# Queries and keys as float16 high and low parts, scores as three products, gate product amid the fourth expert's second layer

**Trace summary.** The page is one execution under the profiler, slowest core; times in us unless marked ns, Lnnn a source line. Parts: engine busy times, 40 slices in busy tenths (PEclk is TensorE's granted clock), DMA queues, the critical chain, the costliest instruction groups (busy, mean ns, idle before and its releaser), DMA issues.

```text
span 4675.7 us, 176556 instructions
## 1 busy us (share of the span) xinstructions
PE 4522.9 (97%) x68740; PEld 3569.3 (76%) x68740; DVE 3589.0 (77%) x9395; ACT 3003.3 (64%) x6016; POOL 1745.6 (37%) x1932
## 2 busy tenths in 40 slices
PE   6999999999999999999999999999999999999998
PEld 4777777777777777777777777777777777777776
DVE  7777777777777777777777777777777777777775
ACT  4666666666666666666666666666666666666665
POOL 2333333333333333333333333433333333333333
PEclk9999999999999999999999999999999999999999
DMA  1111111111111111111111111111111111111110
GB/s 45 34 28 28 27 34 28 29 27 34 28 29 27 34 28 29 27 34 28 29 27 34 27 29 27 33 27 29 28 33 27 29 28 33 28 29 28 33 28 15
DMA packets 233551, 137.53 MB, mean 29 GB/s; under 512 B 183502, under 2 KB 233425, under 8 KB 233522
## 3 DMA queue, kind: packets, MB, share of 16 engines
q1 hardware_dynamic: 230760, 135.70, 12.3%
q10 hardware_dynamic: 2762, 1.42, 0.1%
HBM read 40.66 MB, written 19.27 MB: 13 GB/s over the span
## 4 chain that ended last, share of the span: by engine, by line
PE 92%; ACT 4%; issue 2%; DVE 1%; ACTq 0%; POOL 0%; DMA 0%; POOLq 0%; DVEq 0%
PE mm L384 25%; PE mm L499 23%; PE ps_s L426 12%; PE mm L453 9%; PE mm L437 9%; PE mm L463 6%; PE mm L411 4%; PE mm L495 2%; PE mm L395 2%; ACT probT L646 1%; ACT vd L646 1%; PE mm L474 1%; ACT q L646 1%; DVE prob L817 0%; DVE prob L838 0%
## 5 line engine op out<-in xcount | busy, mean ns | idle before, releaser
L499 PE MATMUL mm<-w2s,hT 128*64 128x96 f32 x21504 | 1221.6, 249 | 0.0
L1077 POOL TENSOR_TENSOR weighted<-yb,gate 128x384 f32<-128x384 f32 x512 | 443.1, 865 | 2078.8 <-ACT yb L646 2078.8
L499 PEld LDWEIGHTS mm<-w2s,hT 128*64 128x64 f32 x21504 | 1116.3, 137 | 0.0
L704 ACT ACTIVATE hT<-mm,drop 128x392 f32<-128x392 f32 x1536 | 772.4, 594 | 107.7 <-PE mm L384 106.0
L646 ACT ACTIVATE yb<-mm 128x384 f32<-128x384 f32 x512 | 251.9, 492 | 795.1 <-PE mm L499 795.1
L817 DVE SCALAR_TENSOR_TENSOR prob<-ps_s,score_scale,bias 128x392 f32<-128x392 f32 (+1 forms) x1024 | 487.2, 517 | 311.7 <-PE ps_s L426 311.7
L646 ACT ACTIVATE vd<-mm 64x384 f32<-64x384 f32 x1024 | 496.7, 485 | 352.5 <-PE mm L411 343.4
L426 PE MATMUL ps_s<-kd,q 128*64 128x196 f32 x6144 | 639.2, 337 | 3.4 <-DVE prob L817 3.4
L1081 POOL TENSOR_TENSOR acc<-acc,weighted 128x384 f32<-128x384 f32 x512 | 613.9, 1199 | 40.2
L646 ACT ACTIVATE probT<-mm 128x392 f32<-128x392 f32 (+1 forms) x1024 | 369.6, 413 | 282.1 <-PE mm L437 281.9
L426 PEld LDWEIGHTS ps_s<-kd,q 128*64 128x64 f32 x6144 | 419.0, 135 | 145.7 <-issue 62.8
(11 more groups left out here) (137 smaller groups left out, 7883.0 us busy)
## 6 DMA issues: line engine op xcount, KB each, us to landing
kd<-k SPq DMA_DIRECT2D x512, 147.0 KB, 2.9
x_in<-in_x SPq DMA_DIRECT2D x384, 42.0 KB
xr<-in_x SPq DMA_DIRECT2D x384, 42.0 KB
out<-acc SPq DMA_DIRECT2D x384, 42.0 KB
x_in<-in_x SPq DMA_DIRECT2D x128, 21.0 KB
xr<-in_x SPq DMA_DIRECT2D x128, 21.0 KB
out<-acc SPq DMA_DIRECT2D x128, 21.0 KB
w1s<-in_w ACTq DMA_DIRECT2D x1, 576.0 KB
```

Source lines behind the costliest of these rows:

```text
L499: ins = nc.tensor.matmul(ps_h[SLOT * odd:SLOT * odd + SLOT, t * C:(t + 1) * C], hT[:, e * EC + j, at:at + SLOT], w2s[:, e * EC + j, :], st ...
L704: done(u, f"up{n}", nc.scalar.activation(hT[:, n, 0:T], ps[:, 0:T], ACT.Gelu, scale=drop[:, 1:2]))
L1077: nc.gpsimd.tensor_tensor(weighted[:, :, :], yb[e % 2][:, :, :], gate[:, :, e:e + 1].broadcast_to([128, TILES, C]), ALU.mult).then_inc(wei ...
```

**Starting point.**

| What | Value |
|---|---|
| time, median of 3 (lowest to highest) | 4682.99 us (4677.52 to 4683.45) |
| profiled execution: own time, span | 4677.52 us, 4675.7 us |
| busy: PE, DVE, ACT, POOL | 97%, 77%, 64%, 37% |
| granted TensorE clock | 0.999 |
| one turn, from 2300.47 to 2336.70 us: span; busy PE, DVE | 36.23 us; 35.45, 28.12 us |
| score products (L426), all: count, busy, mean | x6144, 639.2 us, 337 ns |
| second norm's multiply `that<-that,rs`, 128x384: mean | 995 ns |
| first norm's multiply `xhat<-xhat,rs`, 128x384: mean | 557 ns |
| chain that ended last: PE, ACT, DVE | 92%, 4%, 1% |
| keys to kd (L310): DMAs, KB each, issue to landing | x512, 147.0 KB, 2.9 us |

**Reference program.**

```python
def block(x):
    x = x + attention(_ln_c(x), w_qkv, pos_emb, w_out, b_out)
    t = tokens(x)
    return t + moe(_ln_t(t), gate_w, gate_b, w1, b1, w2, b2)

def attention(x, ...):
    x = jnp.roll(x, shift=(-3, -3), axis=(1, 2))
    q, k, v = (win(p) for p in jnp.split(x @ w_qkv.T, 3, axis=-1))   # (16, 12, 64 windows, 49, 32)
    dots = jnp.einsum('bhwid,bhwjd->bhwij', q, k) * scale
    dots = dots + pos_emb[rel[:, :, 0], rel[:, :, 1]] + mask
    out = jnp.einsum('bhwij,bhwjd->bhwid', jax.nn.softmax(dots), v)
    return jnp.roll(unwin(out) @ w_out.T + b_out, shift=(3, 3), axis=(1, 2))

def moe(x, ...):
    probs = jax.nn.softmax(x @ gate_w + gate_b)
    masked = probs * top2_mask(probs)
    masked = masked / (masked.sum(-1, keepdims=True) + 1e-09)
    h = gelu(jnp.einsum('bsd,edh->ebsh', x, w1) + b1)
    y = jnp.einsum('ebsh,ehd->ebsd', h, w2) + b2
    return jnp.einsum('bse,ebsd->bsd', masked, y)
```

**Patch.** Queries and keys are scaled by 0.25 and kept as float16 high and low parts. ACT writes the high part from PSUM, as it wrote the float32 one; a new DVE instruction for each of the six chunks of a turn, `kq_low`, writes the low part and hands back the PSUM bank. The scores are high-high, high-low and low-high products summed in PSUM, and score_scale makes up for the 0.25. The keys' DMAs carry both parts, the same bytes in runs of half the length. The gate product moves from ahead of the fourth expert's second layer into its middle, the query product q2 goes ahead of the transpose T2, and DVE's order is rearranged: `centre`, `normalise` and `tT_low` of the second norm come later. The diff, with the lines that only declare or pass on cut:

```diff
...
@@ -69,7 +70,7 @@
 VALUES = [f"v{n}" for n in range(PAIRS)]
 UPS = [f"up{n}" for n in range(UP)]
 PREP = ["T1", "k0", "k1", "k2", "q0", "v0", "q1", "q2", "v1", "v2", "v3"]
-FRONT = ["y", "T1", "k0", "k1", "k2", "q0", "v0", "q1", "T2", "q2", "v1", "v2", "gate", "v3"]
+FRONT = ["y", "T1", "k0", "k1", "k2", "q0", "v0", "q1", "q2", "T2", "v1", "gate", "v2", "v3"]
 TAIL = UPS
 FRONT_LAST = ["y", "T2", "gate"]
 FIRST_TURN = -2
@@ -186,9 +187,9 @@
         rs1, rs2 = sb("rs1", [128, TILES]), sb("rs2", [128, TILES])
         xhat = sb("xhat", [128, TILES, C])
         xT = [sb(f"xT_{n}", [C, TW], F16) for n in ("high", "low")]
-        q = sb("q", [128, CHUNKS, TW])
-        k = sb("k", [128, CHUNKS, T])
-        kd = sb("kd", [128, CHUNKS, HC, T])
+        q = sb("q", [128, 2, CHUNKS, TW], F16)
+        k = sb("k", [128, 2, CHUNKS, T], F16)
+        kd = sb("kd", [128, 2, CHUNKS, HC, T], F16)
         vd = sb("vd", [128, NW, HP, 2 * D])
         prob = [sb(f"prob{n}", [128, HEADS, SLOT]) for n in range(PAIRS)]
         probT = [sb(f"probT{n}", [128, HP, 2, N]) for n in range(2)]
...
@@ -307,7 +309,8 @@
             def spread_keys():
                 for h in range(HC):
                     r = slice(h * D, h * D + D)
-                    sp.dma_start(kd[r, :, h, :], k[r, :, :]).then_inc(kd_done, 16)
+                    sp.dma_start(kd[r, :, :, h, :].rearrange("p n c t -> p (n c) t"),
+                                 k[r, :, :, :].rearrange("p n c t -> p (n c) t")).then_inc(kd_done, 16)
 
             def move(pairs, done, inwards):
                 for tile, dram in pairs:
@@ -420,11 +423,12 @@
                 if not (isinstance(i, int) and i == 0 and p == 0):
                     pe.wait_ge(logits_done, i * PAIRS + p)
                 for c in range(CHUNKS):
-                    for w2 in range(2):
-                        w = 2 * p + w2
-                        o = ps_s[c // 2][SLOT * w2:SLOT * w2 + SLOT, (c % 2) * HC * N:(c % 2 + 1) * HC * N]
-                        ins = nc.tensor.matmul(o, q[:, c, w * N:w * N + SLOT], kd[:, c, :, w * N:w * N + N],
-                                               start=True, stop=True)
+                    for n, (a, b) in enumerate(((0, 0), (0, 1), (1, 0))):
+                        for w2 in range(2):
+                            w = 2 * p + w2
+                            o = ps_s[c // 2][SLOT * w2:SLOT * w2 + SLOT, (c % 2) * HC * N:(c % 2 + 1) * HC * N]
+                            ins = nc.tensor.matmul(o, q[:, a, c, w * N:w * N + SLOT],
+                                                   kd[:, b, c, :, w * N:w * N + N], start=n == 0, stop=n == 2)
                 ins.then_inc(scores_done, 1)
 
             def turn_probs(made, i, p):
...
@@ -549,9 +555,9 @@
                 u, made = Uses(d), Uses(d, 1)
                 up, attended, prepared = valid(d + 1), valid(d + 2), valid(d + 3)
 
-                def down(e):
+                def down(e, tiles=range(TILES)):
                     if valid(d):
-                        ffn_down(made, d, e)
+                        ffn_down(made, d, e, tiles)
 
                 if up:
                     out_project(u, d + 1)
@@ -579,19 +585,19 @@
                 if attended:
                     turn_probs(made, d + 2, 2)
                 if prepared:
-                    queries(u, (1,))
+                    queries(u, (1, 2))
+                if attended:
+                    attend(made, d + 2, 2)
                 if up:
                     second_norm(u, d + 1)
                 if prepared:
-                    queries(u, (2,))
-                if attended:
-                    attend(made, d + 2, 2)
-                if prepared:
                     values(u, 1)
+                down(3, (0, 1))
+                if up:
+                    gate_scores(u)
+                if prepared:
                     values(u, 2)
-                if up:
-                    gate_scores(u)
-                down(3)
+                down(3, (2, 3))
                 if attended:
                     turn_probs(made, d + 2, 3)
                 if prepared:
@@ -655,7 +661,7 @@
             def chunk_copies(u, name, dst, chunks):
                 for c in chunks:
                     ps = full(u, f"{name}{c}")
-                    done(u, f"{name}{c}", copy(dst[:, c, 0:T], ps[:, 0:T]))
+                    nc.scalar.activation(dst[:, 0, c, 0:T], ps[:, 0:T], ACT.Copy, scale=DIM).then_inc(kq_high, 1)
 
             def values_copy(u, n, s):
                 ps = full(u, f"v{n}")
@@ -749,11 +755,10 @@
                 if attended:
                     probT_copy(d + 2, 2)
                 if prepared:
-                    chunk_copies(u, "q", q, (1,))
+                    chunk_copies(u, "q", q, (1, 2))
                 if up:
                     tT_copy(u)
                 if prepared:
-                    chunk_copies(u, "q", q, (2,))
                     values_copy(u, 1, d + 3)
                     values_copy(u, 2, d + 3)
                 if up:
@@ -873,6 +878,14 @@
                 dve.wait_ge(high_done, s + 1)
                 nc.vector.tensor_tensor(dst, src, high, ALU.subtract).then_inc(mm_read[u.bank(name)], 1)
 
+            def kq_low(u, s, name, dst, chunks, at):
+
+                for n, c in enumerate(chunks):
+                    dve.wait_ge(kq_high, s * 2 * CHUNKS + at + n + 1)
+                    nc.vector.scalar_tensor_tensor(dst[:, 1, c, 0:T], mm[u.bank(f"{name}{c}")][:, 0:T], DIM,
+                                                   dst[:, 0, c, 0:T], ALU.mult, ALU.subtract).then_inc(
+                        mm_read[u.bank(f"{name}{c}")], 1)
+
             def xT_low(u, s):
                 low_halves(u, "T1", xT_view(1), rolled_view(mm[u.bank("T1")]), xT_view(0), xT_high, s)
 
...
@@ -985,6 +999,8 @@
             u = Uses(FIRST_TURN, 1)
             dve.wait_ge(mm_filled[u.bank("T1")], 1)
             xT_low(u, 0)
+            kq_low(u, 0, "k", k, (0, 1, 2), 0)
+            kq_low(u, 0, "q", q, (0, 1, 2), 3)
             dve.wait_ge(turned_pos, 1)
             nc.vector.tensor_copy(posrT[:, :], ps_o[0:N, 0:128]).then_inc(mirror_step, 1)
             halve(1)
@@ -1014,28 +1030,37 @@
                     probabilities(d + 2, 1)
                 if attended:
                     logits(d + 2, 3)
+                if prepared:
+                    kq_low(u, d + 3, "k", k, (0, 1), 0)
+                if attended:
+                    outputs_copy(d + 2, 0)
                 if up:
                     tile_stats(x1, st2, stats2)
-                if attended:
-                    outputs_copy(d + 2, 0)
+                if prepared:
+                    kq_low(u, d + 3, "k", k, (2,), 2)
+                    kq_low(u, d + 3, "q", q, (0,), 3)
                 if up:
                     aggregate(st2, mv2, stats2, mean2, d + 1)
-                    centre(that, x1, mv2, mean2, centred2, d + 1)
                 if attended:
                     probabilities(d + 2, 2)
                     outputs_copy(d + 2, 1)
                 if up:
+                    centre(that, x1, mv2, mean2, centred2, d + 1)
+                if prepared:
+                    kq_low(u, d + 3, "q", q, (1, 2), 4)
+                if up:
                     normalise(that, rs2, rstd2, centred2, that_done, d + 1)
                 if attended:
                     probabilities(d + 2, 3)
-                if up:
-                    tT_low(u, d + 1)
                 if valid(d + 4):
                     dve.wait_ge(x_loaded, (d + 5) * 4 * 16)
                     norm_stats(x_in, st1, mv1, stats1, mean1, d + 4)
+                if attended:
+                    outputs_copy(d + 2, 2)
+                if up:
+                    tT_low(u, d + 1)
+                if valid(d + 4):
                     centre(xhat, x_in, mv1, mean1, centred1, d + 4)
-                if attended:
-                    outputs_copy(d + 2, 2)
                 if up:
                     gate_logits(u, d + 1)
                     gate_ranks(d + 1)
```

More of the change, by code:

```diff
@@ L55 @@
 LIFT = 2.0 ** 9
+DIM = 0.25
 EXPONENT = 0x7F800000
@@ L226, in metaformer_block @@
         xT_high = sem("xT_high")
+        kq_high = sem("kq_high")
         tT_high = sem("tT_high")
@@ L483, in ffn_up, with ffn_down @@
                                                 lambda h: tT[h][:, 0:T]))
[L485 to L493, removed]
+            def ffn_down(made, s, e, tiles=range(TILES)):
+                if tiles[0] == 0:
+                    if e == 0:
+                        tail_over(made, BANK_H)
+                    copied(pe, made, UPS[(e + 1) * EC - 1])
+                    if not (first(s) and e == 0):
+                        pe.wait_ge(yb_done, s * E + e)
+                    if first(s) and e == 0:
+                        pe.wait_ge(b2_step, 5)
+                for t in tiles:
                     for odd, at in halves(t):
@@ L501, in ffn_down @@
                                                    start=False, stop=(j == EC - 1))
```

(35 more changed lines are left out.)

**Predicted.** PE was taken to bound the kernel, busy 35.45 of a turn's 36.23 us. Of 2.3 us a turn saved, 1.2 would stay after a new gate wait, 150 us in all, giving 4525 us, range 4415 to 4610.

**Outcome.** Run time went up by 5.8%.

The changed kernel took 4954.14 us (median of 4 runs, 4952.5 to 4955.71) against 4682.65 us before: ratio 1.058, 95% interval 1.0567 to 1.0592. That is 271 us more, where 158 us less had been forecast. The profiled execution's span is 4950.7 us against 4675.7, with the granted TensorE clock at 0.999 in both.

The account below looks back on a forecast made before the run.

Parts of the forecast that it names:

- two old waits: PE's waits for the copies of v1 (0.57 us a turn) and q1 (0.18 us), both forecast to go.
- The gate's move: Gate product on PE: its 0.57 us a turn wait for v1's copy was forecast to go.
- The low parts: On DVE ahead of tT_low: six new instructions at 0.48 us, 2.9 us a turn, in an engine busy 28.12 of 36.23.
- The wait at the gate product: On PE: a new wait of about 1.4 us for tT_low, replacing that for v1's copy; next scores start about unchanged.
- The scores' saving: On PE: nine float16 products, 0.76 us, replace a pair's 1.15 us; 0.39 us less four times, 1.56 us a turn.
- the forecast's first sum: Whole kernel, nothing given back: scores and both waits save 2.3 us a turn, 295 us, to about 4390.
- The slow case: DVE's six low parts stretched 0.44 us beside POOL, 2.6 us into the gate's wait: about 4850 us; slower by over 0.2%: 0.04.

**Why the prediction was wrong.**

**The direction.** Forecast was 4525 us (4415 to 4610) and 0.94 for faster; measured was 4954, 5.8% slower. The main cause is the order in which DVE and ACT take their work around the second norm and the gate, once the low parts of queries and keys stand in it, and not the amount of that work. Three moves of existing instructions, with all low parts and float16 products kept, took the kernel from 4954.14 over 4817.17 and 4732.58 to 4673.36 us: 281 us, the whole loss of 271 and a little more. In size they are the gate's exponential behind v2's copy on ACT (137 us), the low part of T2 behind the first norm's statistics and an output copy (85 us), and the second norm's multiply behind the low parts of q1 and q2 (59 us). Each is what its move gave back on top of the ones before. The new order alone, without float16 scores and low parts, took 4678.19 us and lost nothing, so the loss takes both. In PE's time: its work fell by 54 us and two old waits of 96 us went, and four new waits of 425 us came.

**The gate's move was taken for a pure gain; this is the step that failed most.** The forecast struck out the gate product's wait of 0.57 us a turn and asked nothing about what follows the product. The way goes on to DVE, to ACT for an exponential, and back to DVE, which in its order takes the next strip's logits behind the gate. ACT's order was left as it was, with v2's copy ahead of the exponential, while PE's order had put v2's product behind the gate product. So the exponential came after a product and a copy that it doesn't need, DVE was idle for 1.49 us, and PE waited 0.75 and 0.35 us a turn (96.3 and 45.1 us over 128) at the output copy and at the logits. With the new order alone on the kernel before, two such waits gave back what the order had won: 4678.19 us against 4678.64, 96.4 us of waits gone and 96.1 us come. The Trainium skill states the rule in "PSUM — Partial Sum Buffer", section "Engine vs sequencer instructions": the queues of ScalarE, VectorE and GpSimdE are "strict FIFO". The trace agrees: the exponential's input was there at 2315.30, ACT was idle until 2315.45, and the exponential ran at 2316.46, behind the copy that began then.

**The low parts were counted as work, not as meetings.** The forecast laid them end to end at 0.48 us each, 2.9 us a turn. As work they were as forecast: two of them held DVE from 2309.04 to 2309.99 in the turn read. But they also wait for ACT's high parts: 234 us of DVE's time over the run, 1.13 us of it in each turn ahead of q1, with the second norm's multiply standing behind. The forecast had no wait for T2, the transpose behind that multiply, and it waited 0.91 us a turn. With the low parts cut to one column the kernel still took 4870.98 us: 83 us of the loss came back, and the rest stayed.

**The wait at the gate product was right in size, in part by luck.** Forecast were 1.4 us a turn for `tT_low`, the low part of T2; measured were 1.33. But both sides of it came later in the turn than forecast: the low part ended at 23.6 us and not at 22.2, and PE had half of the layer done at 22.4 and not at 20.8, so the difference stayed. For the time it is the delay itself that counts: the next strip's scores started 1.5 us later in the turn, not at the same place.

**The scores' saving was mis-sized.** The forecast gave PE 0.39 us back for each of four pairs of windows a turn, 1.56 us a turn or 200 us in all. PE's busy time fell by 54 us (4522.9 to 4469.3), 0.42 us a turn. The direction of the step was right, but with this, the two old waits of 96 us gone and no new wait at all, the kernel would have come to about 4533 us, an estimate, and not to the 4390 of the forecast's first sum. Three parts of the miss can be seen. The nine products of a pair were put at 0.76 us by the value products' pace and took 0.88. The 1.15 us that they replace holds for the later pairs of a turn; the next strip's first pair held PE for 1.05. And of the 115 us by which PE's busy time for the scores fell (639.2 to 524.4), 61 came back in its other products: the value product v0, for one, started 0.88 us after the start of the product ahead of it and not 0.74, at 2304.15, where the low part of k2, whose bank it takes, had ended at 2304.10. The rest of the 61 us is open. Why a pair of 196 columns takes 0.098 us where one of 192 took 0.083 was not tried; operands of 128 against 96 partitions and the strided keys are two differences.

**The slow case was named with the wrong mechanism.** The prediction gave DVE's instructions stretched by POOL, six times 0.44 us, as the strongest way to slower. The six low parts weren't stretched: all 768 took between 0.55 and 0.57 us. Two small gate instructions were: they took 0.85 and 0.91 us beside POOL's `weighted` and `acc`, and 0.23 and 0.22 us once the exponential's earlier start had moved them away. That is 1.3 us of the same delay to the logits, beside the 1.1 us of waiting for the exponential, and both lie in the 137 us that the exponential's move gave back. The Trainium skill, "SBUF — State Buffer", section "Who interferes with whom", says that a DVE instruction with two SBUF inputs contends with a GpSimd instruction that reads SBUF. The trace agrees for these two; the low parts read one of their two inputs from PSUM, and two of them kept their pace beside POOL's `acc` (2308.68 to 2309.67).

**What to carry to other kernels.**

When a product is moved, follow its result to the end, through every engine, and move the consumers on in-order engines with it: an instruction that waits stops everything behind it. Price a new instruction on a second engine by its work and by when its input comes, and put in the gap what is ready. A busy share does not tell whether an engine has too much to do: DVE at 82% was 27% of the chain here, and DVE at 85% in a better order, with the same instructions, was 12% of it in a kernel 281 us shorter.

**Not expected.**

- A wait in the wrong place cost more than its length. With the gate product put back ahead of the fourth expert's layer, PE waited 0.91 and then 2.35 us with only T2 and v1's product between, and was granted 0.50 and 0.55 of its clock for the next 7 us. The layer and its transposes took 5.5 us in place of 3.2, v2 and the gate product 1.46 in place of 0.81, and the kernel 5315.66 us; its mean granted clock was 0.917. In the changed kernel, with waits of 0.91 and 1.33 us and with v1's product and half of a layer between, the clock stayed at 0.999. The Trainium skill, "TensorE: Matmul & The Clock Gate", section "What's actually happening", states two levels, 1.2 and 2.4 GHz; the 0.50 is the lower of them.
- The half of an expert's layer ahead of the gate product was worth 361 us in the changed kernel (4954.14 against 5315.66), while in the kernel before, as a part of the new order, it won nothing (4678.19 against 4678.64). What it was worth was the clock: the 3.0 us a turn that the lower clock cost without it are about 380 us over 128 turns, an estimate.
